# A mixture-of-experts layer behind attention: expert outputs weighed in the turned layout, gates spread by DMA, sums on GpSimd, half of the rounding on ScalarE

## The chip, the cores and the metric

The kernel runs on the 8 cores of one Trainium2 chip. Each core computes two of the sixteen sequences and no core waits for another. The metric is device microseconds of the slowest core, as the median of three runs. Engines are named as in the profile: PE is TensorE (PEld its weight loads), DVE is VectorE, ACT is ScalarE, POOL is GpSimd, SP is the queue that issues most DMAs.

## The reference

Sixteen sequences of 256 tokens with 128 features pass one layer: attention with 16 heads and relative positions, residual and layer norm, then a mixture of 8 experts of which every token keeps its two with the largest gate scores, residual and layer norm again.

```python
x = L0_attn_w
x = _layernorm(x + _L0_attn_ref(x, Wq, Wk, Wv, Wr, u_bias, v_bias))
# _L0_ffn_ref:
gate_scores = softmax(x @ Wg + bg)
topk_scores, topk_idx = top_k(gate_scores, 2)
h = relu(einsum('bnd,edf->ebnf', x, W1) + b1)        # 8 experts, 128 -> 512
eo = einsum('ebnf,efd->ebnd', h, W2) + b2            # 512 -> 128
output = sum(topk_scores * eo[topk_idx])
x = _layernorm(x + output)
```

## The kernel before

**Stages.** A core holds 512 tokens in four tiles of 128. The attention runs in 16 steps `s`; the score work of a step on PE is `content(s)` (L410), `turn_probs(s-2)` (L442) and `relative(s)` (L427). After every four steps a part is complete: `value_products` (L458), `turn_heads` (L470) and, on DVE, `norm_heads` (L709). Parts 0 and 1 make the first 256 tokens ready, parts 2 and 3 the others.

**Experts.** The 512 tokens are two passes of 256. A pass is 8 experts times 4 chunks of 128 hidden units, so 64 chunks `n` in all. `hidden(n)` is three matmuls of 256 columns (L590 to L592: high and low parts of tokens and weights stand in for full precision). ACT adds the bias and takes the relu (`h_full`, L1046), DVE rounds that to `h_high` (L856), and POOL subtracts to get `h_low` (L300); DVE does that subtraction for every fourth chunk (`by_dve`). `expert_out(m)` (L604, L605, L607) is three more matmuls, six chunks behind (`LAG_Y`), the last of them on `h_low`. When an expert's four chunks are in PSUM, ACT adds `b2` (`copy_expert`, L1032), PE turns the result into token rows with two transposes (`turn_expert`, L614), and DVE multiplies by the gate and adds to the tokens (`add_expert`, L868).

**Order.** Every engine runs its own instructions in the order in which they are written, and semaphores hold it where data is not there yet. PE's loop over `n` issues `hidden(n)`, then special steps at fixed `n` (`AT_TURN`, `AT_VALUES` and so on), then `expert_out(n - 6)`. ACT and DVE run the same loop with their own work. In the attention, ACT's step `s` is: copy the turned probabilities, perhaps a rounding of expert weights (the tables `AHEAD_OF_EXPS` and `BEHIND_EXPS` say which), `take_exps(s)`, and where a layer norm needs it `take_root`, a square root with another function table. `h_full` has five buffers, so ACT's chunk `n` waits for the subtraction of chunk `n - 5`. PSUM has three or four banks for hidden chunks, so `hidden(n)` waits until ACT has read the chunk that was in its bank.

**First pass.** The tokens of pass 0 are normalised while the attention still runs on the others: `add_residual(0)` and `take_root(1)` at step 11, `turn_tokens(0)` on PE behind `relative(13)`, `logits(0)` behind `relative(14)`.

```python
LAG_Y = 6
LOW_BY_DVE = 4
Y_BANK, YT_BANK, XT_BANK = (3, 5), 4, 7
def by_dve(n):
    return n % LOW_BY_DVE == 1
```

## Time and profile before

| | us |
|---|---|
| three runs | 145.75, 145.84, 146.06 |
| median | 145.84 |
| the profiled execution | 146.06 |
| its span, core 5, the slowest | 144.3 |
| spans of the eight cores | 143.1 to 144.3 |
| PE busy | 136.8 (95% of the span) |
| DVE, ACT, POOL busy | 104.4, 99.0, 74.2 |
| mean granted clock of TensorE, core 5 | 0.986 of full speed |

The span runs from the first to the last instruction of the slowest core; 1.8 us of the execution lie outside it. A row's "idle before" is idle time of that engine just before the instruction, with what ended it.

### The profile page before, as it was taken

What the parts mean: (1) busy time and instruction counts of PE and PEld (TensorE: products, weight loads), DVE (VectorE), ACT (ScalarE), POOL (GpSimd) and SP (SyncE); (2) the same over time, 40 slices, a digit from 0 to 9 for tenths busy, and PEclk for the clock granted to TensorE, in tenths of its full rate; (3) what the DMA queues carried; (4) which work ended last, traced back from release to release, by engine and by line L of the source; (5) the groups of instructions that cost most, each with busy time, mean ns of one, the idle gap of its engine ahead of it and who ended that gap; (6) DMA issues with size and microseconds to landing.
All of it is one profiled execution on the core that took longest, in us unless ns stands there. A gap on an engine that the chain in (4) does not pass through costs nothing.

```text
span 144.3 us, 5063 instructions; the slowest of 8 cores (143.1 to 144.3 us)
## 1 busy us (share of the span) xinstructions
PE 136.8 (95%) x2088; PEld 121.2 (84%) x2088; DVE 104.4 (72%) x242; ACT 99.0 (69%) x229; POOL 74.2 (51%) x81
## 2 busy tenths in 40 slices
PE   7999999999999999999999999999999999999940
PEld 7475768779878989989899898999989999999920
DVE  0087996578349483577936779886997999989952
ACT  4178975998548766487994586469749777796510
POOL 8100532356196939539063016666666677866730
PEclk9999999999999999999999999999999999999995
DMA  4997000022222530000000000000000000001001
GB/s 124 201 327 240 17 5 5 0 80 73 74 72 81 133 90 5 7 0 5 0 5 5 0 0 7 2 5 0 0 2 5 0 0 0 5 0 39 2 0 36
DMA packets 7335, 5.95 MB, mean 41 GB/s; under 512 B 656, under 2 KB 6032, under 8 KB 7312
## 3 DMA queue, kind: packets, MB, share of 16 engines
q1 hardware_dynamic: 7024, 5.23, 12.7%
q10 hardware_dynamic: 288, 0.39, 1.0%
q8 instruction: 16, 0.26, 0.9%
q14 instruction: 7, 0.06, 0.1%
HBM read 5.36 MB, written 0.26 MB: 39 GB/s over the span
## 4 chain that ended last, share of the span: by engine, by line
PE 84%; DVE 7%; issue 4%; ACT 2%; POOL 1%; DVEq 0%; ACTq 0%
PE ps L427 21%; PE ps L410 12%; PE ps L442 10%; PE ps L458 5%; PE ps L590 4%; PE ps L592 4%; PE ps L607 4%; PE ps L591 4%; PE ps L604 4%; PE ps L605 3%; DVE h_high L856 3%; PE ps L366 3%; PE ps L495 3%; PE ps L614 2%; DVE x_sb L868 2%
## 5 line engine op out<-in xcount | busy, mean ns | idle before, releaser
L300 POOL TENSOR_TENSOR h_low<-h_full,h_high 128x256 fp32r<-128x256 f32 x48 | 36.0, 769 | 22.6 <-DVE h_high L856 22.6
L1046 ACT ACTIVATE h_full<-ps,small 128x256 f32<-128x256 f32 x64 | 29.0, 477 | 12.1 <-PE ps L592 11.0
L974 ACT ACTIVATE probs<-ps,neg_max 128x256 f32<-128x256 f32 x64 | 25.1, 479 | 12.6 <-DVE neg_max L804 12.5
L427 PE MATMUL ps<-table,rel_rows 128*32 128x4 f32 (+60 forms) x1024 | 32.3, 275 | 0.3 <-issue 0.3
L427 PEld LDWEIGHTS ps<-table,rel_rows 128*32 128x32 f32 x1024 | 25.0, 110 | 6.3 <-issue 2.4
L804 DVE TENSOR_REDUCE neg_max<-ps 128x4 f32<-128x1024 f32 x15 | 18.4, 1224 | 11.9 <-PE ps L427 11.8
L856 DVE CAST h_high<-h_full 128x256 fp32r<-128x256 f32 x64 | 22.0, 369 | 3.5 <-ACT h_full L1046 3.3
L279 POOL TENSOR_TENSOR key_rows<-q_key,first_in 128x1024 fp32r<-128x1024 f32 x7 | 14.4, 2060 | 15.0 <-DVE q_key L662 15.0
L410 PE MATMUL ps<-keys,key_rows 128*128 128x256 f32 x128 | 19.5, 295 | 0.0
L590 PE MATMUL ps<-xh,w1h 128*128 128x256 f32 x64 | 19.3, 301 | 0.0
L410 PEld LDWEIGHTS ps<-keys,key_rows 128*128 128x128 f32 x128 | 16.3, 189 | 3.3 <-issue 2.9
L604 PE MATMUL ps<-h_high,w2h 128*128 128x256 f32 x64 | 18.5, 289 | 0.0
L607 PE MATMUL ps<-h_low,w2h 128*128 128x256 f32 x64 | 18.2, 284 | 0.3 <-POOL h_low L300 0.3
L605 PE MATMUL ps<-h_high,w2l 128*128 128x256 f32 x64 | 17.9, 280 | 0.0
L591 PE MATMUL ps<-xl,w1h 128*128 128x256 f32 x64 | 17.9, 280 | 0.0
L592 PE MATMUL ps<-xh,w1l 128*128 128x256 f32 x64 | 17.9, 280 | 0.0
L707 DVE COPY probsT<-ps 128x512 f32<-128x512 f32 x17 | 11.5, 684 | 7.9 <-PE ps L458 5.8
L350 POOL TENSOR_TENSOR w2l<-raw,w2h 128x512 fp32r<-128x512 f32 x8 | 10.1, 1281 | 13.8 <-ACT w2h L962 13.8
L442 PE MATMUL ps<-later,probs 128*128 128x128 f32 x128 | 16.6, 273 | 0.0
L350 POOL TENSOR_TENSOR w1l<-raw,w1h 128x512 fp32r<-128x512 f32 x8 | 10.2, 1280 | 12.0 <-ACT w1h L962 12.0
L442 PEld LDWEIGHTS ps<-later,probs 128*128 128x128 f32 x128 | 14.3, 141 | 0.2
L607 PEld LDWEIGHTS ps<-h_low,w2h 128*128 128x128 f32 x64 | 12.0, 188 | 0.6 <-POOL h_low L300 0.5
(88 smaller groups left out, 232.5 us busy)
## 6 DMA issues: line engine op xcount, KB each, us to landing
raw<-W_dram SPq DMA_DIRECT2D x16, 256.0 KB, 6.2
table_sb<-table_in_dram SPq DMA_DIRECT2D x1, 320.5 KB, 6.3
wT_sb<-wT_dram ACTq DMA_DIRECT2D x1, 256.0 KB, 3.7
wtok_sb<-w_tok_dram SPq DMA_DIRECT2D x1, 256.0 KB, 7.8
out_dram<-out_sb SPq DMA_DIRECT2D x2, 128.0 KB, 1.8
first_in<-queries_in_dram SPq DMA_DIRECT2D x1, 152.0 KB, 3.5
later<-later_in_dram ACTq DMA_DIRECT2D x1, 128.0 KB, 6.5
small<-small_in_dram SPq DMA_DIRECT2D x1, 24.0 KB, 5.4
```

The lines of the kernel that those rows point to most:

```text
L300: return engine.tensor_tensor(h_low[:, n % HBUF, :], h_full[:, n % FBUF, :], h_high[:, n % HBUF, :].bitcast(F32), ALU.subtract)
L410: nc.tensor.matmul(ps[:, bank, cols], rows.rearrange("p i h b -> p (i h b)"), keys[:, sg, k, :], start=k == 0 and t % 2 == 0, stop=False)
L427: last = nc.tensor.matmul(ps[g * STRIP:g * STRIP + n * SR, bank, cols.start + j0:cols.start + j1], lhs, table[:, sg, window:window + j1 - ...
L442: last = nc.tensor.transpose(ps[:, T_BANK + jh, t * P:(t + 1) * P], probs[:, e % 2, t, jh * P:(jh + 1) * P], ident)
L590: nc.tensor.matmul(o, w1h[:, e, part], xh[:, half, :], start=True, stop=False)
L591: nc.tensor.matmul(o, w1h[:, e, part], xl[:, half, :], start=False, stop=False)
L592: nc.tensor.matmul(o, w1l[:, e, part], xh[:, half, :], start=False, stop=True).then_inc(h_done, 1)
L604: nc.tensor.matmul(o, high, h_high[:, m % HBUF, :], start=c == 0, stop=False)
L607: nc.tensor.matmul(o, high, h_low[:, m % HBUF, :], start=False, stop=c == FC - 1).then_inc(h_used, 1)
L856: nc.vector.tensor_copy(h_high[:, n % HBUF, :], h_full[:, n % FBUF, :]).then_inc(h_high_done, 1)
L974: last = nc.scalar.activation(probs[:, s % 2, t, :], ps[:, bank, cols], ACT.Exp, bias=neg_max[:, s % 2, t:t + 1], scale=1.0)
L1046: nc.scalar.activation(h_full[:, n % FBUF, :], ps[:, h_bank(n), 0:PTOK], ACT.Relu, bias=b1_sb[:, n % CHUNKS:n % CHUNKS + 1], scale=1.0).th ...
```

## The change

**Weighing.** The expert output stays in the turned layout (features on partitions, tokens along the row). There a token's gate is no scalar of a partition, so the gates have to lie in every partition: `turn_gates` (PE) turns the gates, `copy_gate_rows` (ACT) copies them to `gate_rows` [8, 256], SP writes these to DRAM and reads them back into all 128 partitions, in two halves of four experts (`gate_all`). One instruction of DVE, `weigh_expert`, then adds `b2` and multiplies by the gate, from PSUM.

**Summing.** POOL adds up the first six experts of a pass in `y_sum` (`sum_expert`, five additions), and PE turns that sum once. The last two experts of a pass (`ALONE`) are turned by themselves. So a pass has three turns (`turn_output`) and three additions to the tokens (`add_output`) in place of eight each. `copy_expert`, `turn_expert` and `add_expert` are gone.

**Rounding.** For even chunks ACT makes `h_high` itself, by a second relu from PSUM (`by_act`, `high_part`); DVE rounds the odd ones.

**Gates.** Two exps with a running sum in place of one exp, a subtraction and a sum; the sort and the match are kept.

**Places.** In the attention each `turn_heads` and `norm_heads` goes one step forward, `add_residual(0)` and `take_root(1)` from step 11 to 10, `turn_tokens(0)` and `logits(0)` to steps 12 and 13, roundings of weights 11 and 12 one step or place back. In the expert loop most places go forward (`AT_...`).

```diff
+HIGH_BY_ACT = 2
-        Y_BANK, YT_BANK, XT_BANK = (3, 5), 4, 7
-        FIRST_H_BANK, BETWEEN_H_BANK, H_BANK = (0, 1, 6), (0, 1, 2), (0, 1, 2, 6)
+        Y_BANK, YT_BANK, LATE_BANK, XT_BANK, GT_BANK = (3, 4, 7), 5, 5, (7, 5), (6, 5)
+        FIRST_H_BANK, BETWEEN_H_BANK, H_BANK = (0, 1, 7), (0, 1, 2), (0, 1, 2, 6)
...
-        AT_TURN, AT_VALUES, AT_HEADS, AT_RESIDUAL, AT_ROOT, AT_NORMALISE = 4, 8, 10, 11, 14, 17
-        AT_XT, AT_SPLIT, AT_LOGITS, AT_EXP = 22, 24, 27, 28
-        OUT_MOMENTS = CHUNKS + LAG_Y + 3 + 2 * FC
+        AT_TURN, AT_VALUES, AT_HEADS, AT_RESIDUAL, AT_ROOT, AT_NORMALISE = 4, 7, 9, 10, 12, 14
+        AT_XT, AT_SPLIT, AT_LOGITS, AT_EXP = 18, 20, 25, 27
+        AT_GATES = {26: 0, 29: 1, 30: 2, 31: 3}
+        AT_GATE_ROWS = 37
+        ALONE = 2
+        SUMS = E - ALONE - 1
+        AT_TURN_Y = {CHUNKS + LAG_Y: (0, 0), CHUNKS + LAG_Y + 2: (0, 1), CHUNKS + LAG_Y + 5: (0, 2),
+                     ALL_CHUNKS + LAG_Y - 3: (1, 0), ALL_CHUNKS + LAG_Y - 1: (1, 1)}
+        LATE_WEIGH = FC
+        OUT_MOMENTS = CHUNKS + LAG_Y + 8
...
+        def weigh_at(k):
+            return (k + 1) * FC + LAG_Y + (LATE_WEIGH if k % E < E // 2 else 0)
+        def by_act(n):
+            return n % HIGH_BY_ACT == 0
...
+                    sp.wait_ge(gate_rows_done, half + 1)
+                    sp.dma_start(rows_dram[half], gate_rows[:, half, :]).then_inc(rows_stored, 16)
+                    sp.wait_ge(rows_stored, 16 * (half + 1))
+                    for first in (0, E // 2):
+                        some = slice(first, first + E // 2)
+                        sp.dma_start(gate_all[:, half, some].rearrange("p e t -> p (e t)"),
+                                     rows_dram[half, some].rearrange("e t -> (e t)").partition_broadcast(P)).then_inc(
+                                         gates_spread[first > 0], 16)
...
+                def sum_expert(k):
+                    half, e = k // E, k % E
+                    pool.wait_ge(y_weighed, k + 1)
+                    nc.gpsimd.tensor_tensor(y_sum[:, half, :], y_sum[:, half, :], y_sb[:, k % 2, :],
+                                            ALU.add).then_inc(y_summed, 1)
+                    pool.wait_ge(y_summed, half * SUMS + e)
+                for n in range(ALL_CHUNKS + LAG_Y):
+                    if n < ALL_CHUNKS and not by_dve(n):
+                        wait_high(pool, n)
+                        pool.wait_ge(h_full_done, n + 1)
                         low_part(nc.gpsimd, n).then_inc(low_by_pool, 1)
+                    for k in range(ALL_EXPERTS):
+                        if n == weigh_at(k) + 1 and 0 < k % E <= SUMS:
+                            sum_expert(k)
...
+                def turn_output(half, stage):
+                    k = half * E + SUMS + stage
+                    if stage == 0:
+                        pe.wait_ge(y_summed, (half + 1) * SUMS)
+                    else:
+                        pe.wait_ge(y_weighed, k + 1)
+                    if half or stage:
+                        pe.wait_ge(y_added, half * (ALONE + 1) + stage)
+                    src = y_sb[:, k % 2, :] if stage else y_sum[:, half, :]
...
+                    nc.vector.scalar_tensor_tensor(dst, ps[:, Y_BANK[k % len(Y_BANK)], 0:PTOK], b2_sb[:, e:e + 1],
+                                                   gate_all[:, half, e, :], ALU.add, ALU.mult).then_inc(y_weighed, 1)
...
-                    if s == LAST_PART - 1:
+                    if s == LAST_PART - 2:
                         take_root(1)
-                    if s == LAST_PART + 1:
-                        round_tokens(0)
...
+                def high_part(n):
+                    if n >= HBUF:
+                        act.wait_ge(h_used, n - HBUF + 1)
+                    nc.scalar.activation(h_high[:, n % HBUF, :], ps[:, h_bank(n), 0:PTOK], ACT.Relu,
+                                         bias=b1_sb[:, n % CHUNKS:n % CHUNKS + 1], scale=1.0).then_inc(high_by_act, 1)
```

How the order on the engines moves is shown for three places.

ACT in the attention, steps 10 to 12, before (`L974` is the exps of a step, `L951` the copy of the turned probabilities, `L962` a rounding of weights, `L983` the root):

```order
L974 ACTIVATE probs<-ps,neg_max 128x256 x4
L962 CAST w2h<-raw 128x512
L951 COPY probsT<-ps 128x8x64
L962 CAST w2h<-raw 128x512
L974 ACTIVATE probs<-ps,neg_max 128x256 x4
L983 ACT_TABLE_LOAD
L983 ACTIVATE root<-mv,eps 128x2
L951 COPY probsT<-ps 128x8x64
L974 ACT_TABLE_LOAD
L974 ACTIVATE probs<-ps,neg_max 128x256 x4
```

and now (`L1064`, `L1041`, `L1052`, `L1073` are the same four):

```order
L1064 ACTIVATE probs<-ps,neg_max 128x256 x4
L1073 ACT_TABLE_LOAD
L1073 ACTIVATE root<-mv,eps 128x2
L1041 COPY probsT<-ps 128x8x64
L1064 ACT_TABLE_LOAD
L1064 ACTIVATE probs<-ps,neg_max 128x256 x4
L1052 CAST w2h<-raw 128x512
L1041 COPY probsT<-ps 128x8x64
L1052 CAST w2h<-raw 128x512
L1064 ACTIVATE probs<-ps,neg_max 128x256 x4
```

The root stands behind the exps of step 10, where it stood behind those of step 11, and two roundings of weights stand behind it that stood ahead of it.

POOL at the end of the second pass, now (`L336` is the subtraction for `h_low`, `L405` the sum; before, all 48 subtractions stood in one row with nothing between them):

```order
L336 TENSOR_TENSOR h_low<-h_full,h_high 128x256 x15
L405 TENSOR_TENSOR y_sum<-y_sum,y_sb 128x256
L336 TENSOR_TENSOR h_low<-h_full,h_high 128x256 x3
L405 TENSOR_TENSOR y_sum<-y_sum,y_sb 128x256
L336 TENSOR_TENSOR h_low<-h_full,h_high 128x256 x3
L405 TENSOR_TENSOR y_sum<-y_sum,y_sb 128x256 x2
L336 TENSOR_TENSOR h_low<-h_full,h_high 128x256 x3
L405 TENSOR_TENSOR y_sum<-y_sum,y_sb 128x256
```

The last sum stands behind the subtraction of the last chunk, 63; the first of the five stands behind that of chunk 51.

PE at the end, before: chunks 62 and 63 of `expert_out` with the turns of the last two experts (`L614`):

```order
L607 MATMUL ps<-h_low,w2h 128x256
L614 MATMUL ps<-later,y_sb 128x128 x2
L604 MATMUL ps<-h_high,w2h 128x256
L605 MATMUL ps<-h_high,w2l 128x256
L607 MATMUL ps<-h_low,w2h 128x256
L614 MATMUL ps<-later,y_sb 128x128 x2
```

and now (`L677`, `L678`, `L680` are `expert_out`, `L696` is `turn_output`), chunks 60 to 63:

```order
L680 MATMUL ps<-h_low,w2h 128x256
L696 MATMUL ps<-later,y_sum 128x128 x2
L677 MATMUL ps<-h_high,w2h 128x256
L678 MATMUL ps<-h_high,w2l 128x256
L680 MATMUL ps<-h_low,w2h 128x256
L677 MATMUL ps<-h_high,w2h 128x256
L678 MATMUL ps<-h_high,w2l 128x256
L680 MATMUL ps<-h_low,w2h 128x256
L696 MATMUL ps<-later,y_sb 128x128 x2
L677 MATMUL ps<-h_high,w2h 128x256
L678 MATMUL ps<-h_high,w2l 128x256
L680 MATMUL ps<-h_low,w2h 128x256
```

The turn of the sum stands ahead of the last three chunks of `expert_out`, and a second turn ahead of the last one.

## Rows read from the trace of the kernel before

**Rows 1.** Busy us (and instructions) of PE, PEld, DVE, ACT, POOL; clock, DMA share, GB/s
```profile
82.60:134.70 52.10, 51.48 (x492) 50.80 (x484) 46.86 (x145) 39.10 (x90) 33.12 (x45) 1.00 0.02 5
134.70:144.30 9.60, 4.02 (x29) 3.24 (x27) 5.24 (x20) 1.75 (x5) 2.89 (x4) 0.79 0.05 14
```

**Rows 2.** Chain that ended last: start, us, what
```profile
126.80 0.22 PE ps L614 x2
...
129.85 0.22 PE ps L614 x2
```

**Rows 3.** Timeline of PE, the tail: start, us, instruction, idle before
```profile
134.60 0.28 PE L592 MATMUL ps<-xh,w1l 128*128 128x256 f32 x1
...
138.20 0.38 PE L607 MATMUL ps<-h_low,w2h 128*128 128x256 f32 x1
139.15 0.44 PE L614 MATMUL ps<-later,y_sb 128*128 128x128 f32 x2 [0.57 <-ACT y_sb L1032]
```

**Rows 4.** Timeline of ACT around the root of pass 0's output
```profile
126.27 1.28 ACT L983 ACT_TABLE_LOAD   x1
...
127.76 0.82 ACT L1046 ACTIVATE h_full<-ps,small 128x256 f32<-128x256 f32 x2
128.48 0.47 ACT L1032 ACTIVATE y_sb<-ps,small 128x256 f32<-128x256 f32 x1
```

**Rows 5.** Groups by line: busy us, mean ns, idle before and its releaser
```profile
L300 POOL TENSOR_TENSOR h_low<-h_full,h_high 128x256 fp32r<-128x256 f32 x48 | 36.0, 769 | 22.6 <-DVE h_high L856 22.6
```

**Rows 6.** DMA issues: KB each, median us from issue to landing
```profile
raw<-W_dram SPq DMA_DIRECT2D x16, 256.0 KB, 6.2
```

**Rows 7.** Timeline of DVE, steps 10, 11 and 13 of the attention
```profile
61.30 1.22 DVE L679 TENSOR_TENSOR rel_rows<-q_rel,first_in 128x1024 f32<-128x1024 f32 x1
62.43 0.68 DVE L707 COPY probsT<-ps 128x512 f32<-128x512 f32 x1
...
65.29 0.25 DVE L713 RECIPROCAL recip<-ps 128x16 f32<-128x16 f32 x1
...
66.83 0.30 DVE L730 BATCH_NORM_AGGREGATE mv<-stats 128x2 f32<-128x6 f32 x2
...
75.92 0.41 DVE L754 TENSOR_TENSOR xl<-ps,xh 128x256 fp32r<-128x256 f32 x1
```

**Rows 8.** Timeline of ACT, steps 11 to 13 of the attention
```profile
67.21 1.28 ACT L983 ACT_TABLE_LOAD   x1 [0.23 <-DVE mv L730]
...
68.70 0.56 ACT L951 COPY probsT<-ps 128x512 f32<-128x512 f32 x1
69.29 1.28 ACT L974 ACT_TABLE_LOAD   x1
70.58 1.57 ACT L974 ACTIVATE probs<-ps,neg_max 128x256 f32<-128x256 f32 x4
72.03 0.63 ACT L962 CAST w2h<-raw 128x512 fp32r<-128x512 f32 x1
72.53 0.61 ACT L951 COPY probsT<-ps 128x512 f32<-128x512 f32 x1
...
75.16 0.39 ACT L987 CAST xh<-ps 128x256 fp32r<-128x256 f32 x1
```

**Rows 9.** Timeline of PE: turned probabilities of step 12, tokens behind step 13
```profile
65.45 1.03 PE L442 MATMUL ps<-later,probs 128*128 128x128 f32 x8
...
72.32 0.44 PE L477 MATMUL ps<-later,x_sb 128*128 128x128 f32 x2
72.51 1.20 PE L410 MATMUL ps<-keys,key_rows 128*128 128x256 f32 x8
```

**Rows 10.** Timeline of POOL: subtractions without a gap
```profile
124.35 2.24 POOL L300 TENSOR_TENSOR h_low<-h_full,h_high 128x256 fp32r<-128x256 f32 x3 [0.56 <-DVE h_high L856]
127.75 2.23 POOL L300 TENSOR_TENSOR h_low<-h_full,h_high 128x256 fp32r<-128x256 f32 x3 [1.16 <-DVE h_high L856]
```

**Rows 11.** Timeline of DVE: its own subtraction, beside an idle and a busy POOL
```profile
114.42 0.42 DVE L300 TENSOR_TENSOR h_low<-h_full,h_high 128x256 fp32r<-128x256 f32 x1
...
123.23 0.84 DVE L300 TENSOR_TENSOR h_low<-h_full,h_high 128x256 fp32r<-128x256 f32 x1
```

More of the change, by code:

```diff
@@ L462, in value_products, with turn_heads @@
                     last.then_inc(pv_done, 1)
-                def turn_heads(part):
+                def turn_heads(part, bank=OT_BANK):
                     pe.wait_ge(o_copied, part + 1)
@@ L487, in logits, with turn_gates @@
                     for b in range(NB):
-                        last = nc.tensor.matmul(ps[:, XT_BANK, b * E:(b + 1) * E], xfull[:, half, b * P:(b + 1) * P],
+                        last = nc.tensor.matmul(ps[:, XT_BANK[half], b * E:(b + 1) * E], xfull[:, half, b * P:(b + 1) * P],
                                                 wg_sb[:], start=True, stop=True)
                     last.then_inc(logits_done, 1)
+                def turn_gates(half):
+                    pe.wait_ge(gates_made, half + 1)
+                    for b in range(NB):
+                        last = nc.tensor.transpose(ps[0:E, GT_BANK[half], b * P:(b + 1) * P], gate[:, half, b, 0:E],
+                                                   ident)
+                    last.then_inc(gates_turned, 1)
+                LAST_PART = STEPS - PART_STEPS
                 pe.wait_ge(warm_zeroed, 1)
@@ L862, in add_expert @@
                     half, e = k // E, k % E
-                    dve.wait_ge(y_turned, k + 1)
-                    for b in range(NB):
-                        t = half * NB + b
-                        if e >= 1:
-                            dve.wait_ge(y_added, (k - 1) * NB + b + 1)
-                        nc.vector.scalar_tensor_tensor(x_sb[:, t, :], ps[:, YT_BANK, b * P:(b + 1) * P],
-                                                       gate[:, half, b, e:e + 1], x_sb[:, t, :], ALU.mult,
-                                                       ALU.add).then_inc(y_added, 1)
@@ L872, in _ @@
-                for n in range(ALL_CHUNKS + LAG_Y + 3):
-                    if n < ALL_CHUNKS:
+                    dve.wait_ge(h_used, (k + 1) * FC)
+                    if e % (E // 2) == 0:
+                        dve.wait_ge(gates_spread[e // (E // 2)], 16 * (half + 1))
+                    dst = y_sb[:, k % 2, :] if e else y_sum[:, half, :]
+                    if e >= 3:
+                        dve.wait_ge(y_summed, half * SUMS + e - 2)
+                    if half and e in (1, 2):
+                        dve.wait_ge(y_turned, ALONE + 1)
@@ L874, in _ @@
+                for n in range(ALL_CHUNKS + LAG_Y):
+                    if n < ALL_CHUNKS and not by_act(n):
                         high_part(n)
-                    if n == 1:
-                        norm_heads(PARTS - 2)
                     if n == AT_TURN:
@@ L887, in _ @@
                     if n in AT_GATES:
-                        gates(*AT_GATES[n])
-                    m = n - LAG_Y
-                    if m >= FC + 2 and (m - 2) % FC == 0:
-                        add_expert((m - 2) // FC - 1)
+                        gates(1, AT_GATES[n])
+                    for k in range(ALL_EXPERTS):
+                        if n == weigh_at(k):
+                            weigh_expert(k)
+                    if n in AT_ADD_Y:
+                        add_output(*AT_ADD_Y[n])
                     if n == OUT_MOMENTS:
-                        dve.wait_ge(y_added, E * NB)
+                        dve.wait_ge(y_added, ALONE + 1)
                         moments(x_sb, 0)
@@ L986, in round_tokens, with copy_gate_rows @@
                     act.wait_ge(x_turned, half + 1)
-                    nc.scalar.copy(xh[:, half, :], ps[:, XT_BANK, 0:PTOK]).then_inc(x_high, 1)
+                    nc.scalar.copy(xh[:, half, :], ps[:, XT_BANK[half], 0:PTOK]).then_inc(x_high, 1)
                 def gate_exps(half):
                     act.wait_ge(shifted, half + 1)
-                    nc.scalar.activation(gate[:, half, :, 0:E], logit[:, half], ACT.Exp).then_inc(exp_gates, 1)
+                    for b in range(NB):
+                        last = nc.scalar.activation(gate[:, half, b, 0:E], logit[:, half, b, :], ACT.Exp,
+                                                    bias=red[:, b:b + 1], scale=1.0, accum_out=gate_sum[:, b:b + 1])
+                    last.then_inc(exp_gates, 1)
+                def copy_gate_rows(half):
+                    act.wait_ge(gates_turned, half + 1)
+                    nc.scalar.copy(gate_rows[:, half, :], ps[0:E, GT_BANK[half], 0:PTOK]).then_inc(gate_rows_done, 1)
                 LAST_PART = STEPS - PART_STEPS
                 for s in range(STEPS - 1):
+                    if s == LAST_PART + 2:
+                        gate_exps(0)
                     if s >= LAG_T:
```

220 lines of the change are left out of this document (123 added, 97 removed).

## The prediction

> **What bounds the kernel now.** I read the busy times by stretch first, then the chain of waits, then the timelines of single engines at the places that the change moves. The expert loop runs from 82.6 us to the last matmul of `hidden` at 134.72 us (134.60 plus one issue interval of 0.12) [rows 1, 3]. Call that end H. In those 52.10 us PE is busy 51.48 us, at the full granted clock, while ACT has 13 us and POOL 19 us to spare [rows 1]. So until H the kernel is PE's instruction stream, and only what shortens that stream, or holds it, is worth anything. Behind H it is another matter: PE works 4.02 us of 9.60 us [rows 1], and what ends last there are short chains through ACT, DVE and POOL.
>
> PE's stream is regular: the turns of two experts in succession stand 3.05 us apart, 0.22 us of it for the two transposes [rows 2], so a chunk (six matmuls) takes 2.83 / 4 = 0.707 us, and 0.35 us for its `expert_out` half. The last `expert_out` ends at 138.58 us, H + 3.86, and the last turn starts 0.57 us later [rows 3].
>
> **The sum is made against** the profiled execution, 146.06 us with a span of 144.3 us; it lies 0.22 us above the median of 145.84 us, so I add the difference to the median.
>
> **What PE saves.** Before H 13 turns of experts are issued and after the change three turns of sums and two of gates, all of two transposes: 8 x 0.22 = 1.76 us less. `turn_heads` and the turn of the tokens only change places. The rest of what the change takes from DVE (32 roundings, 32 additions to the tokens) and from ACT (16 copies) is not on this path.
>
> **What ACT takes over** is costed at nothing, and PE is the cover. Successive relus start 0.36 us apart, whatever the 0.47 us of one [rows 4], so three for two chunks are 1.08 us of PE's 1.41 us, and in all 16 x 0.36 = 5.8 us come on top of 39.10 busy us out of 52.10 [rows 1]. Without that cover (ACT late by two chunks at a table load) it would cost tenths at a time; I put 0.5 us for the places where the new order meets an engine that is behind: the turn of pass 1's tokens four chunks earlier, and the first sum's turn, which waits for ACT's copy of the gate rows at chunk 37. Bounds: 0 and 1.2 us.
>
> **The gates by DMA.** The second pass's rows leave at chunk 38 and PE needs the first weighed result at chunk 50: 12 x 0.707 = 8.5 us for a store and a load of half the gates (512 KB). A load of 256 KB took 6.2 us from issue to landing with others beside it [rows 6]; two such in a row are 12.4 us, late by 4; one and a short store would be in time. Below nothing there is nothing to gain. I take in time, since the queue is empty then, and keep 1.5 us in the range.
>
> **The step that moves in the attention.** In steps 10 and 11 two things come forward by one step, and a value product, the spreading of the relative rows and the norm now meet in step 10. DVE's norm of the heads must follow the spread that starts at 61.30, so it starts at 62.43 [rows 7]. From that norm to the variance it took 66.83 + 0.30 - 65.29 = 1.84 us [rows 7], so the variance is there at 64.27. ACT waits for it with the root (before, the load came right behind the variance too: the 0.23 us of idle time [rows 8]), and from the load to the start of the copy behind it 1.49 us pass, the copy takes 0.56 us [rows 8]: 64.35 + 1.49 + 0.56 = 66.40. That copy, of step 9's probabilities, is what PE's next turn of probabilities needs, and PE is there at 65.45 [rows 9] (the 0.4 us of the heads only moved within this stretch). **PE stalls 0.95 us.** Before, the same copy stood ahead of the root. Queued behind it on ACT are the second table load, the exps, three roundings of weights and the rounding of the tokens. By the start-to-start times (0.59, 1.29, 1.45, 0.50 [rows 8], a rounding ahead of a copy or exps 0.5 each) the rounding of the tokens starts at about 73.1, and from there to DVE's last split it takes 75.92 + 0.41 - 75.16 = 1.17 us [rows 7, 8]: 74.3 us. PE wants the logits behind `relative(13)`, at 72.32 + 0.2 (the tokens' turn [rows 9]) + 0.95 = 73.5. **A second stall of 0.8 us.** Together 1.75 us; I take 1.6, with 0.5 and 2.2 as bounds, since eight steps stand behind the second.
>
> **The tail.** POOL now carries five sums in the last 13 chunks, and PE's turn of the sum stands ahead of the last three `expert_out`. From chunk 51 to 63 POOL has ten subtractions and five sums. Without a gap one takes 2.23 / 3 = 0.74 us [rows 10]; with five waits on its own result, each taken as the 0.08 us from DVE's variance (66.83 + 0.30) to ACT's load at 67.21 [rows 7, 8], that is 11.5 us. The first can start about 1.1 us behind its matmul (an estimate: a relu of 0.47 us [rows 4], a rounding of the same length at most and two such hops), and chunk 51 lies 12 x 0.707 = 8.5 us ahead of H. So the last sum is ready at H - 8.5 + 1.1 + 11.5 = **H + 4.1**. It can be later: the output root of pass 0 now stands behind chunk 48, right ahead of this stretch. The load and the root held ACT 1.49 us (126.27 to 127.76 [rows 4]), and POOL ran dry for 1.16 us there [rows 10]; that idle time cost nothing before, and is lost now. With it and the mean of 0.769 us [rows 5] (15 x 0.03) it is H + 5.7. I take H + 4.8. PE reaches the turn at H + 1.4 (four `expert_out`) and waits; then 0.22 + 0.70 + 0.22 + 0.35 of work and 0.26 us until the last result: H + 6.55, where it was H + 3.86. **2.7 us later.** Behind it, DVE's weighing from PSUM takes the place of ACT's copy, and one addition that of two: 0.15 us less.
>
> The Trainium skill ("ScalarE: Activation LUTs", What ACT_TABLE_LOAD costs) counts some 1.38 us of draining beside 1.28 us of load at every switch. By it the root would hold ACT 1.4 us longer and the sum be ready at H + 6.2. In this trace the load takes 1.28 us and the next relu starts 1.49 us after it began [rows 4], so nothing of that drain is seen, and I leave it out.
>
> **The sum.** -1.76 (turns) + 0.5 (small waits) + 1.6 (attention) + 2.7 (tail) - 0.15 = +2.9 us: 148.7 us.
>
> **The rivals.**
> - *The attention hides its move.* If ACT's root finds its variance earlier than I reckon, both stalls go, and the tail alone stays: 147.1 us. For it: PE was never held in this stretch before. Against: the spread of 1.13 us stands ahead of the norm, by the order.
> - *Faster: the sums fit beside the subtractions.* PE isn't held at the turn of the sum if the 15 operations are done by H + 1.4, that is in 8.8 us, 0.59 us each. Then the last `expert_out` ends at H + 3.15, 0.7 us earlier than now: -1.76 + 0.5 + 1.6 - 0.7 - 0.15 = -0.5, 145.3 us; with the attention hidden too, 143.7 us. For it: POOL has 19 us to spare over the loop, and spans on POOL are rough in this profile. Against: 48 subtractions with a mean of 0.769 us [rows 5], and the shortest runs at 0.74 us [rows 10].
> - *Slower still: DVE and POOL keep each other out.* A subtraction on DVE took 0.42 us and, beside a busy POOL, 0.84 us [rows 11]. In the last 13 chunks POOL has no gap, and nine operations of DVE read what POOL reads; if each costs POOL 0.2 us as well, the sum is ready 1.8 us later: 150.5 us. For it: the doubled row. Against: POOL's own 0.74 us in that very stretch [rows 10]. The Trainium skill ("SBUF — State Buffer", SBUF: two separate sides) has the two engines share one port pair under an exclusive lock that the loser waits for, which is this rival; the DVE rows agree with it, the POOL rows show little of it.
> - *No change*, where a part of each gain and loss cancels: 145.8 us.
>
> **How the numbers follow.** Forecast 0.48, attention hidden 0.16, sums that fit 0.22, each other's way 0.09, no change 0.05. A measurement of this kernel can tell some 0.2% (0.3 us) from no change. Faster: 0.22; same: 0.05; slower: 0.48 + 0.16 + 0.09 = 0.73. The forecast's own bounds (attention 0.5 to 2.2, sum at H + 4.1 to H + 5.7, small waits 0 to 1.2) give 146.3 to 150.9 if all fell together, and 147.6 to 149.8 for most of it. The range of 8 in 10 leaves out half of the faster case and the slowest: 144.6 to 149.9.
>
> **What would show it.** Right: PE idle about 1 us ahead of the turned probabilities of step 12, released by ACT's copy, and again ahead of the first logits, released by DVE; POOL without a gap from chunk 51 on; PE idle over 2 us ahead of the turn of `y_sum`, released by POOL; some 8 x 0.22 us less of transposes before H. Wrong: POOL's operations at 0.6 us or gaps between them in the last chunks, a root on ACT that waits for nothing in step 10, or PE waiting at chunk 50 for weighed results, which would put the DMA in the place of the sums.

## The result and the profile after

The changed kernel takes 156.1 us, beside 146.06 us for the kernel before on the same chip (medians of five runs each; one of the changed kernel's, at 169.89 us, is not in the ratio): a ratio of 1.0684, with an interval of 1.0664 to 1.0704. Forecast were 148.7 us and a range of 144.6 to 149.9. The sign came out; the loss is 10.0 us instead of 2.9, outside the range. The profiled execution took 156.07 us, with a span of 154.3 us on core 2, from which the rows of the changed kernel come.

Four stretches of PE's records tell where it lies: attention (from the value products of step 10 to the first `hidden`), loop (to the end H of the last `hidden`), tail (to PE's last instruction) and what follows. Medians of the eight cores in us:

| | attention | loop | tail | behind | sum |
|---|---|---|---|---|---|
| before | 26.23 | 52.14 | 4.88 | 4.70 | 87.95 |
| after | 28.67 | 55.70 | 9.12 | 4.63 | 98.12 |
| difference | +2.44 | +3.56 | +4.24 | -0.07 | +10.17 |
| forecast | +1.6 | -1.26 | +2.55 (with what is behind) | | +2.9 |

In some executions on some chips, cores were granted only about 0.82 of TensorE's clock over the whole span and set the time, so that kernels are compared there by the median span of the other cores, called undisturbed: 143.6 us for the kernel before beside `e1` to `e4` and `e9` to `e12`, 144.0 us beside `e5` to `e8`, and 154.2 us for the changed kernel beside `e9` to `e12`. Medians of whole executions there, from which nothing is concluded, are 169.70 us for `e10_after_again`, 169.54 for `e11_keep_clock_again`, 168.14 for `e12_pool_sums_spread_again`, and 163.69 for `e9_spread_and_mended` beside 164.51 for the kernel before.

Busy times by stretch of the changed kernel; the columns are those of [rows 1]:

```profile
84.31:140.00 55.69, 51.07 (x473) 48.89 (x465) 38.98 (x98) 44.85 (x113) 38.53 (x52) 1.00 0.13 42
140.00:145.00 5.00, 1.83 (x14) 1.43 (x12) 2.17 (x5) 0.81 (x3) 4.84 (x7) 0.89 0.00 0
145.00:150.00 5.00, 3.72 (x15) 3.03 (x15) 1.75 (x4) 0.00 (x0) 0.16 (x1) 0.50 0.00 0
```

In the loop on core 2 PE is now idle for 4.6 us where it was for 0.6 [rows 1], and it has hardly less to do (51.07 us for 51.48). In the tail POOL is busy for 4.84 of five microseconds while PE works 1.83 us, and then TensorE's clock stands at 0.50, the lower of its two levels.

The timeline of PE, every wait of over 0.3 us from step 10 to H:

```profile
65.79 1.06 PE L501 MATMUL ps<-later,probs 128*128 128x128 f32 x8 [0.90 <-issue]
73.84 0.58 PE L547 MATMUL ps<-small,xfull 128*128 128x8 f32 x4 [0.95 <-DVE xl L837]
87.74 1.09 PE L501 MATMUL ps<-later,probs 128*128 128x128 f32 x8 [0.32 <-ACT probs L1064]
101.21 0.44 PE L536 MATMUL ps<-later,x_sb 128*128 128x128 f32 x2 [0.54 <-DVE x_sb L821]
116.56 0.38 PE L555 MATMUL ps<-later,gate 128*8 128x128 f32 x2 [0.45 <-DVE gate L868]
119.12 0.41 PE L696 MATMUL ps<-later,y_sum 128*128 128x128 f32 x2 [1.47 <-ACT gate_rows L1088]
121.83 0.41 PE L696 MATMUL ps<-later,y_sb 128*128 128x128 f32 x2 [0.88 <-DVE x_sb L956]
124.73 0.41 PE L696 MATMUL ps<-later,y_sb 128*128 128x128 f32 x2 [0.36 <-DVE x_sb L956]
136.35 0.39 PE L677 MATMUL ps<-h_high,w2h 128*128 128x256 f32 x1 [0.48 <-DVE y_sb L947]
```

The first two are the stalls that the forecast placed in the attention. The first row names no releaser ("issue" is time in which the profile shows nothing that the engine waited for), but ACT's copy of the turned probabilities runs from 65.12 to 65.69, and PE goes on 0.10 us behind it. The four from 116.56 to 124.73 stand within seven chunks (37 to 43) and make 3.16 us. ACT, POOL and DVE around them:

```profile
116.57 0.48 ACT L1139 ACTIVATE h_full<-ps,small 128x256 f32<-128x256 f32 x1 [1.01 <-POOL h_low L336]
...
118.26 0.47 ACT L1139 ACTIVATE h_full<-ps,small 128x256 f32<-128x256 f32 x1 [0.85 <-POOL h_low L336]
118.63 0.34 ACT L1088 COPY gate_rows<-ps 8x256 f32<-8x256 f32 x1
...
120.29 0.47 ACT L1139 ACTIVATE h_full<-ps,small 128x256 f32<-128x256 f32 x1 [0.58 <-PE ps L662]
```

```profile
115.75 0.73 POOL L336 TENSOR_TENSOR h_low<-h_full,h_high 128x256 fp32r<-128x256 f32 x1 [1.31 <-DVE h_high L930]
116.43 0.87 POOL L405 TENSOR_TENSOR y_sum<-y_sum,y_sb 128x256 f32<-128x256 f32 x1
117.38 3.83 POOL L336 TENSOR_TENSOR h_low<-h_full,h_high 128x256 fp32r<-128x256 f32 x5
```

```profile
113.95 0.52 DVE L857 TENSOR_TENSOR gate<-gate,gate_sum 128x16 f32<-128x16 f32 x1
...
114.98 0.49 DVE L947 SCALAR_TENSOR_TENSOR y_sb<-ps,small,gates_area 128x256 f32<-128x256 f32 x1
115.38 0.28 DVE L930 CAST h_high<-h_full 128x256 fp32r<-128x256 f32 x1
...
115.99 0.52 DVE L868 TENSOR_TENSOR gate<-gate,rest 128x16 f32<-128x16 f32 x1
...
116.74 0.84 DVE L336 TENSOR_TENSOR h_low<-h_full,h_high 128x256 fp32r<-128x256 f32 x1
...
120.79 0.56 DVE L930 CAST h_high<-h_full 128x256 fp32r<-128x256 f32 x1 [0.47 <-ACT h_full L1139]
121.28 0.41 DVE L956 TENSOR_TENSOR x_sb<-x_sb,ps 128x256 f32<-128x256 f32 x1
```

Read it backwards. PE's turn of the sum wants the bank that the turned gates lie in, so ACT's copy of them at 118.63; that copy stands behind `h_full` of chunk 37, and this waits for a free buffer, so for POOL's subtraction. POOL is late twice: it ran dry for 1.31 us until DVE's rounding at 115.38, which stands behind steps of the routing (from 113.95 on) and a weighing (114.98), and then it has a sum to make at 116.43. While PE waits, it issues no `hidden`, and now the wait feeds itself: ACT waits for PE at 120.29, DVE's rounding waits for ACT at 120.79, DVE's addition to the tokens stands behind that rounding at 121.28, and PE's next turn, which needs the bank that the addition reads, waits for it until 121.83.

The tail, on PE and on POOL:

```profile
139.87 0.28 PE L662 MATMUL ps<-xh,w1l 128*128 128x256 f32 x1
...
143.17 0.38 PE L680 MATMUL ps<-h_low,w2h 128*128 128x256 f32 x1 [1.73 <-POOL h_low L336]
145.22 0.69 PE L696 MATMUL ps<-later,y_sum 128*128 128x128 f32 x2 [1.66 <-POOL y_sum L405]
...
147.83 0.41 PE L680 MATMUL ps<-h_low,w2h 128*128 128x256 f32 x1
148.83 0.69 PE L696 MATMUL ps<-later,y_sb 128*128 128x128 f32 x2 [0.58 <-DVE y_sb L947]
```

```profile
132.33 0.74 POOL L336 TENSOR_TENSOR h_low<-h_full,h_high 128x256 fp32r<-128x256 f32 x1 [1.15 <-ACT h_high L1128]
...
137.41 0.92 POOL L405 TENSOR_TENSOR y_sum<-y_sum,y_sb 128x256 f32<-128x256 f32 x1
...
140.60 1.71 POOL L405 TENSOR_TENSOR y_sum<-y_sum,y_sb 128x256 f32<-128x256 f32 x2
142.40 2.09 POOL L336 TENSOR_TENSOR h_low<-h_full,h_high 128x256 fp32r<-128x256 f32 x3
144.44 0.72 POOL L405 TENSOR_TENSOR y_sum<-y_sum,y_sb 128x256 f32<-128x256 f32 x1
```

H is 139.99. The last sum ends at 145.16, H + 5.17, and PE's wait for POOL comes in two pieces, ahead of the last matmul of chunk 60 and ahead of the turn. The last `expert_out` ends at 148.24, H + 8.25, where it was H + 3.86 [rows 3]. From the turn to that end 3.02 us pass, and the forecast had 1.75: matmuls follow each other at 0.21 us instead of 0.12.

### The profile page after: what moved, and what is told of

It is laid out like the page before. It is cut to its first block, busy times and chain, and to the rows that moved or that the text cites. A ratio compares the mean times of both kernels' runs of the same rounds, so it can differ in the third digit from the quotient of the medians.

```text
span 154.3 us, 5054 instructions; the slowest of 8 cores (153.5 to 154.3 us)
## 1 busy us (share of the span) xinstructions
PE 136.9 (89%) x2072; PEld 120.4 (78%) x2072; DVE 97.6 (63%) x196; ACT 104.7 (68%) x253; POOL 82.5 (53%) x91
## 4 chain that ended last, share of the span: by engine, by line
PE 52%; POOL 14%; ACT 13%; issue 9%; DVE 5%; DMA 4%; SPq 0%; POOLq 0%; DVEq 0%; ACTq 0%
PE ps L486 16%; POOL h_low L336 9%; PE ps L469 9%; PE ps L501 7%; PE ps L517 5%; ACT h_full L1139 5%; POOL y_sum L405 4%; DMA table_sb<-table_in_dram 4%; ACT probs L1064 3%; ACT h_high L1128 2%; PE ps L696 2%; PE ps L425 2%; PE ps L677 1%; PE ps L680 1%; PE ps L678 1%
## 5 line engine op out<-in xcount | busy, mean ns | idle before, releaser
L336 POOL TENSOR_TENSOR h_low<-h_full,h_high 128x256 fp32r<-128x256 f32 x48 | 35.9, 766 | 20.2 <-ACT h_high L1128 13.6
L1064 ACT ACTIVATE probs<-ps,neg_max 128x256 f32<-128x256 f32 x64 | 25.1, 478 | 12.9 <-DVE neg_max L876 12.9
L486 PE MATMUL ps<-table,rel_rows 128*32 128x222 f32 (+58 forms) x1024 | 31.9, 275 | 0.0
L303 POOL TENSOR_TENSOR key_rows<-q_key,first_in 128x1024 fp32r<-128x1024 f32 x7 | 15.2, 2169 | 14.7 <-DVE q_key L748 14.7
L930 DVE CAST h_high<-h_full 128x256 fp32r<-128x256 f32 x32 | 13.5, 428 | 14.6 <-ACT h_full L1139 14.6
L680 PE MATMUL ps<-h_low,w2h 128*128 128x256 f32 x64 | 18.5, 289 | 1.7 <-POOL h_low L336 1.7
L677 PE MATMUL ps<-h_high,w2h 128*128 128x256 f32 x64 | 19.6, 306 | 0.5 <-DVE y_sb L947 0.5
L660 PE MATMUL ps<-xh,w1h 128*128 128x256 f32 x64 | 18.6, 290 | 0.1
L678 PE MATMUL ps<-h_high,w2l 128*128 128x256 f32 x64 | 18.5, 289 | 0.0
L1128 ACT ACTIVATE h_high<-ps,small 128x256 fp32r<-128x256 f32 x32 | 15.3, 478 | 0.0
```

The costliest lines, as they stand in the source:

```text
L336: return engine.tensor_tensor(h_low[:, n % HBUF, :], h_full[:, n % FBUF, :], h_high[:, n % HBUF, :].bitcast(F32), ALU.subtract)
L486: last = nc.tensor.matmul(ps[g * STRIP:g * STRIP + n * SR, bank, cols.start + j0:cols.start + j1], lhs, table[:, sg, window:window + j1 - ...
L660: nc.tensor.matmul(o, w1h[:, e, part], xh[:, half, :], start=True, stop=False)
L677: nc.tensor.matmul(o, high, h_high[:, m % HBUF, :], start=c == 0, stop=False)
L678: nc.tensor.matmul(o, low, h_high[:, m % HBUF, :], start=False, stop=False)
L680: nc.tensor.matmul(o, high, h_low[:, m % HBUF, :], start=False, stop=c == FC - 1).then_inc(h_used, 1)
```

## The experiments

The theory after the result: three separate losses, each by an order of instructions (root ahead of a copy; PE's turns too close behind work that ACT, POOL and DVE still have to do; POOL's sums ahead of the end), and a fourth, the clock that falls while PE waits. Rivals stand in each expectation.

**The root behind the copy** (`e1_root_behind_copy`):

```diff
-        AHEAD_OF_EXPS = {4: 1, 6: 4, 7: 6, 8: 7, 9: 9, 10: 10, 12: 12, 13: 14, 14: 15}
-        BEHIND_EXPS = {2: 0, 4: 2, 5: 3, 6: 5, 8: 8, 11: 11, 12: 13}
+        AHEAD_OF_EXPS = {4: 1, 6: 4, 7: 6, 8: 7, 9: 9, 10: 10, 13: 12, 14: 14}
+        BEHIND_EXPS = {2: 0, 4: 2, 5: 3, 6: 5, 8: 8, 11: 11, 13: 13, 14: 15}
...
+                    if s == LAST_PART - 1:
+                        take_root(1)
...
-                    if s == LAST_PART - 2:
-                        take_root(1)
```

> The changed kernel with ACT's order in the attention altered alone: the root of step 10 goes behind the copy of step 9's probabilities, and the roundings of weights 12 and 13 behind the rounding of the tokens. Theory (the two stalls of 0.90 and 0.95 us in the attention are ACT's queue behind the root): the first goes, the second shrinks to about 0.3, so the expert loop starts 1.5 us earlier and the kernel takes 154.6 us against 156.1. Rival (POOL sets the end anyway, whenever the loop starts): the loop starts earlier, but the time stays at 155.8 to 156.3.

Measured: 155.37 us, ratio 1.0643 [1.0601, 1.0686]; attention 27.45 instead of 28.67 us, loop and tail unchanged (55.69, 9.19), spans 153.0 for 154.2. PE's first stall is gone, and of the second this is left:

```profile
72.87 0.58 PE L547 MATMUL ps<-small,xfull 128*128 128x8 f32 x4 [0.25 <-DVE xl L837]
```

So the stalls in the attention are ACT's order around the root (its place, and that of the roundings moved with it), and by the spans the 1.2 us saved there stay saved until the end. The time fell by 0.7 us, half of the 1.5 expected, with an interval of about 0.6 us to either side.

**The sums on VectorE** (`e2_sums_on_dve`): the call leaves POOL's loop for DVE's, and the addition is DVE's.

```diff
-                    for k in range(ALL_EXPERTS):
-                        if n == weigh_at(k) + 1 and 0 < k % E <= SUMS:
-                            sum_expert(k)
...
+                        if n == weigh_at(k) + 1 and 0 < k % E <= SUMS:
+                            sum_expert(k)
```

> The changed kernel with the ten sums done by DVE in place of POOL, at the same chunks. Theory (POOL's queue is what makes the gate rows late at chunk 37, holds PE twice in the tail and so lets TensorE's clock fall): the wait for the gate rows falls from 1.5 us to under 0.5, the two waits of 1.7 us in the tail to under 0.6 together, the granted clock of the tail stays at its upper level while PE works, and the time is 149 to 151 us. Rival 1 (PE's turns wait for DVE's additions and for the gates by DMA, whoever sums): the stretch of chunks 37 to 43 stays as long and only the tail shortens: 151 to 153 us. Rival 2 (DVE becomes the engine that is late): 153 us or more.

Measured: 152.39 us, ratio 1.0449 [1.0396, 1.0502]; tail 6.09 instead of 9.12, loop 54.98 instead of 55.70. PE's waits at the three places:

```profile
118.68 0.41 PE L685 MATMUL ps<-later,y_sum 128*128 128x128 f32 x2 [0.73 <-ACT gate_rows L1087]
121.64 0.41 PE L685 MATMUL ps<-later,y_sb 128*128 128x128 f32 x2 [1.13 <-DVE x_sb L953]
...
143.34 0.44 PE L685 MATMUL ps<-later,y_sum 128*128 128x128 f32 x2 [1.56 <-DVE y_sum L944]
```

Rival 1 came: the tail shortens, and the cluster at chunks 37 to 43 stays. POOL's sums are 3.0 us of the tail, the fall of the clock behind them included. Of the cluster they are little: the wait for the gate rows is halved, and the next one grows by 0.25. That leaves the order as the cause to be tried.

**The clock kept up** (`e3_keep_clock`, and again as `e11_keep_clock_again` beside `e10_after_again`, the changed kernel unaltered):

```diff
+                def keep_busy():
+                    pe.wait_ge(h_full_done, ALL_CHUNKS - 3)
+                    for _ in range(14):
+                        nc.tensor.matmul(ps[:, 0, 0:PTOK], w1h[:, 0, 0:P], xh[:, 0, :], start=True, stop=True)
...
+                    if m == ALL_CHUNKS - 4:
+                        keep_busy()
...
+                    if n == ALL_CHUNKS + LAG_Y - 3:
+                        keep_busy()
```

> The changed kernel with 14 matmuls on a bank that nobody reads any more, put into each of PE's two waits in the tail (ahead of the last matmul of chunk 60 and ahead of the turn of the sum). They add nothing to the result. Theory (the clock falls in the 4 us in which PE does next to nothing, and the last three chunks and three turns then run at half speed): the last sum is ready as before, some 5.2 us behind the last hidden matmul, the granted clock of the last work is the upper level, and the time is 154.2 us, 1.9 us less than 156.1. Rival (the last chunks are slow because of their own waits on DVE and POOL): 155.8 to 156.4 us.

> The changed kernel unaltered, on the same chip as the runs sent with it, as the base for the next two. Expected: 156.1 us, ratio 1.068, attention 28.7, loop 55.7, tail 9.1.

> The kernel of e3_keep_clock (28 matmuls on nobody's data put into TensorE's two long waits behind the last hidden matmul), on the same chip as the changed kernel. Theory (the last matmuls at 1.2 GHz cost 1.0 us, as the tails of e3_keep_clock showed): tail 8.1 instead of 9.1 and a time 0.7 to 1.0 us under e10_after_again's. Rival (the shorter tail is no shorter time): the same time as e10_after_again, within 0.3 us.

The stretch 143.00 to 148.25, of the changed kernel and of `e3_keep_clock` (clock behind POOL's column):

```profile
143.00:148.25 5.25, 3.42 (x14) 2.92 (x14) 0.84 (x2) 0.00 (x0) 2.16 (x4) 0.59 0.00 0
```

```profile
143.00:148.25 5.25, 4.66 (x36) 4.00 (x34) 1.82 (x5) 0.00 (x0) 2.93 (x5) 1.00 0.00 0
```

The tail is 8.12 us on every undisturbed core of both runs, where the changed kernel has 9.12 (8.8 to 9.5 on its eight cores) and, in its second run, 9.2 to 9.6. From the start of the sum's turn to the end of the last `expert_out` it is 1.81 us on each of these cores, where the changed kernel has 2.30 to 3.04; the sum itself is ready no earlier (H + 5.24). The median span falls from 154.2 to 153.0 and 153.3 us. The time doesn't: 156.01 us, ratio 1.0704 [1.0653, 1.0755], so the 1.9 us expected of it did not come. Outside the span lie 2.1 to 2.5 us in `e3_keep_clock`, 1.8 us in the kernel before, and 1.8 to 2.0 us in `e11_keep_clock_again`, which is the same kernel; why isn't known. So the clock's share is shown for the tail (1.0 us by the medians) and the span, not for the time.

**ScalarE's rounding alone** (`e4_act_rounds_alone`): the kernel before, with the second relu for even chunks.

```diff
+HIGH_BY_ACT = 2
...
-                    if n < ALL_CHUNKS:
+                    if n < ALL_CHUNKS and not by_act(n):
                         high_part(n)
...
+                        if by_act(n):
+                            high_part(n)
```

> The kernel before with one part of the change alone: ACT makes h_high of even chunks by a second relu from PSUM, DVE that of odd ones. Theory (PE bounds the loop, ACT and DVE both have time): 145.7 to 146.4 us against 146.06. Rival (ACT, with 32 operations more and its 16 copies of expert outputs still there, falls behind at the table loads and holds PE): 147 us or more.

Measured: 146.32 us, ratio 1.0042 [1.0014, 1.0071]. Loop 52.18, as before; tail 4.35 instead of 4.88; median span 143.1 for 143.6. The time is 0.4% longer, as here too more lies outside the span (2.2 to 3.2 us). Inside it the rounding costs nothing and gives half a microsecond in the tail.

**The turns spread** (`e5_dve_sums_spread_turns` is e2 with this; `e6_pool_sums_spread_turns` and `e12_pool_sums_spread_again` are the changed kernel with it):

```diff
-        AT_TURN_Y = {CHUNKS + LAG_Y: (0, 0), CHUNKS + LAG_Y + 2: (0, 1), CHUNKS + LAG_Y + 5: (0, 2),
+        AT_TURN_Y = {CHUNKS + LAG_Y + 1: (0, 0), CHUNKS + LAG_Y + 5: (0, 1), CHUNKS + LAG_Y + 9: (0, 2),
...
-        AT_ADD_Y = {CHUNKS + LAG_Y + 2: (0, 0), CHUNKS + LAG_Y + 4: (0, 1), CHUNKS + LAG_Y + 7: (0, 2),
+        AT_ADD_Y = {CHUNKS + LAG_Y + 2: (0, 0), CHUNKS + LAG_Y + 6: (0, 1), CHUNKS + LAG_Y + 10: (0, 2),
...
-        OUT_MOMENTS = CHUNKS + LAG_Y + 8
+        OUT_MOMENTS = CHUNKS + LAG_Y + 11
```

> The kernel with the sums on DVE, and the three turns of the first pass's output moved from chunks 38, 40 and 43 to 39, 43 and 47 (their additions to 40, 44 and 48, the norm behind them by three chunks). Theory (what is left of the stalls between chunks 37 and 47 is PE's order: a turn placed too soon behind ACT's copy of the gate rows and behind DVE's addition): the waits of 0.73, 1.13 and 0.36 us go, the loop shrinks from 54.98 to 53.0 us, and the time is 150.4 us against 152.4. Rival (DVE is late by itself, so PE waits for it wherever the turn stands): 152 us or more.

> The changed kernel, sums on POOL, with the same three turns moved as in the run beside it. Theory (two causes that add up: POOL's late subtractions hold ACT, and the turns stand too soon): the waits of 0.88 and 0.36 us for DVE's additions go, and of the 1.47 us for the gate rows 0.7 us, the loop shrinks from 55.7 to about 53.9 us, the tail stays at 9.1 us, 154.3 us. Rival (all of it is POOL's lateness, which only shows elsewhere when the turn moves): 156 us.

> The kernel of e6_pool_sums_spread_turns (the changed kernel with the turns of pass 0's outputs at chunks 39, 43 and 47 instead of 38, 40 and 43, and their additions after them), on the same chip as the changed kernel. Theory (the cluster of waits at chunks 37 to 43 costs 2.7 us with the sums on GpSimd, and nothing takes it up again): loop 53.0, time 2.2 to 2.9 us under e10_after_again's, about 153.5. Rival (GpSimd falls behind by as much as TensorE gains, and the end waits longer): time within 1 us of e10_after_again's.

Measured by undisturbed cores, over the kernel before on the same chip: e5 147.75 us (16 cores), 3.75 us over it, where e2 had 150.0 and 6.4; e6 151.85 (42 cores) and e12 151.55 (16 cores), 7.9 over it, where the changed kernel has 154.2 and 10.6. The loop of e5 is 51.3 us on both undisturbed cores of its profile (e2: 54.98), that of e6 53.02 (after: 55.70). PE's waits of over 0.3 us from chunk 37 on in e6, core 4:

```profile
116.19 0.38 PE L555 MATMUL ps<-later,gate 128*8 128x128 f32 x2 [0.45 <-DVE gate L868]
117.86 0.39 PE L680 MATMUL ps<-h_low,w2h 128*128 128x256 f32 x1 [0.33 <-POOL h_low L336]
...
140.34 0.38 PE L680 MATMUL ps<-h_low,w2h 128*128 128x256 f32 x1 [1.86 <-POOL h_low L336]
142.39 0.44 PE L696 MATMUL ps<-later,y_sum 128*128 128x128 f32 x2 [1.66 <-POOL y_sum L405]
```

The cluster is gone but for the wait for the gates at 116.19, with the same work on every engine: 2.7 us of the loop with the sums on POOL, 3.7 with them on DVE. One chunk more for the first turn and four instead of two or three between the turns were all it lacked. A part comes back in the tails. e6's is 9.60 us, 0.2 to 0.5 more than the changed kernel's two runs have, as the rival has it in part. e5's is 6.70 us on one of its undisturbed cores and 7.93 on the other, where e2 has 6.09: the sum is ready 0.6 us later behind H, and on the second core the clock fell besides. So of e5's 3.7 us, some 2.7 are left by the spans.

**The output root at the end** (`e8_root_at_end`), out of the last chunks in which POOL has no slack:

```diff
-        OUT_ROOT = OUT_MOMENTS + 2
-        OUT_NORMALISE = OUT_MOMENTS + 5
+        OUT_ROOT = ALL_CHUNKS - 1
+        OUT_NORMALISE = ALL_CHUNKS + LAG_Y - 1
```

> The changed kernel with the root of the first pass's output moved from behind chunk 48 to behind chunk 63 on ACT, and the normalisation that needs it to the end of DVE's loop. Theory (the 1.5 us that the root holds ACT there come straight on top of POOL's unbroken queue): POOL's idle time of 1.15 us ahead of the last stretch goes, the last sum is ready at about 4.0 us behind the last hidden matmul in place of 5.2, and the time is 154.9 us. Rival (the queue on POOL is set by its own 15 operations and by DVE's, the idle time is made up): 156 us.

Measured: spans of 152.75 us (16 undisturbed cores), 8.75 us over the kernel before on the same chip, for 10.6. The last `hidden` and the turn of the sum on core 1, whose H is 138.91:

```profile
138.79 0.28 PE L662 MATMUL ps<-xh,w1l 128*128 128x256 f32 x1
...
141.75 0.38 PE L680 MATMUL ps<-h_low,w2h 128*128 128x256 f32 x1 [1.39 <-POOL h_low L336]
143.79 0.44 PE L696 MATMUL ps<-later,y_sum 128*128 128x128 f32 x2 [1.66 <-POOL y_sum L405]
```

It starts at H + 4.9 instead of H + 5.2 on all four undisturbed cores, not at the H + 4.0 expected, and the loop is 0.87 us shorter on three of them. The root at chunk 48 cost POOL the 1.15 us of idle time at 132.33, and about as much comes back, most of it in the loop. The normalisation on DVE (1.48 us) moved with the root, and PE's wait of 0.48 us at 136.35, which DVE ended, is gone too; how much each of the two is worth wasn't separated.

**Everything together** (`e7_best_order`, then `e9_spread_and_mended`): e5 with the root behind the copy, the sums right behind their weighing, and pass 1's tokens a little later. e7 also moved the weighings of experts 2 and 3 of each pass:

```diff
-        AT_XT, AT_SPLIT, AT_LOGITS, AT_EXP = 18, 20, 25, 27
+        AT_XT, AT_SPLIT, AT_LOGITS, AT_EXP = 20, 22, 25, 27
-        LATE_WEIGH = FC
+        LATE_WEIGH = 4, 4, 2, 0, 0, 0, 0, 0
```

> The kernel with the sums on DVE and spread turns, and besides: the root behind the copy of step 9's probabilities, the rounding of weight 11 back in step 10 and those of 12 to 15 behind the rounding of the tokens; the turn of the second half's tokens two chunks later; experts 2 and 3 of a pass weighed two and four chunks earlier, each sum right behind its weighing. Theory (every stall seen has a cause in the order, so with the order mended only PE's saving is left): attention 27.0 us from the value products of step 10 to the first expert matmul against 28.67, loop 51 us, tail under 5.2 us, 145.0 to 146.5 us. Rival (DVE, which now does the sums as well, is the bound at the end of the second pass): 147 to 149 us.

```diff
-        AT_XT, AT_SPLIT, AT_LOGITS, AT_EXP = 18, 20, 25, 27
-        AT_GATES = {26: 0, 29: 1, 30: 2, 31: 3}
+        AT_XT, AT_SPLIT, AT_LOGITS, AT_EXP = 19, 21, 26, 28
+        AT_GATES = {27: 0, 30: 1, 31: 2, 32: 3}
...
-                        if n == weigh_at(k) + 1 and 0 < k % E <= SUMS:
+                        if n == weigh_at(k) and 0 < k % E <= SUMS:
```

> The sums on VectorE, the turns of pass 0's outputs four chunks apart, the root of content(1) behind the copy of its step with the softmax tables put back to keep the same content ahead, the last sums right behind their weighing, and pass 1's tokens turned, split and routed one chunk later. Theory (the loss is the sum of three separate losses, each with its own mend): attention 27.1 us (as in e7_best_order, on every core), first to last hidden matmul 50.8 (e5_dve_sums_spread_turns had 51.3 on its two undisturbed cores, of which 0.53 is TensorE's wait for VectorE's tokens at chunk 18), tail 5.8, out 4.65: 88.35 against 87.95 in the kernel before, so 146.0 to 147.0 us, ratio about 1.003. Rival (VectorE is the bound with the sums on it, and a wait that is mended turns up at the next place, as in e7_best_order): loop 52.5 or more, 148 us or more.

Measured by undisturbed cores: e7 146.5 us (32 cores; its fastest execution took 148.47 us), e9 145.65 us (28 cores). e7's attention is the 27.06 us expected, but its loop (53.21) and its tail (5.76) are longer, and that execution lies in its rival's range. e9's stretches are 27.07, 52.23, 6.06 and 4.66 us: 2.1 more than the kernel before in sum, with a loop between the 50.8 expected and the rival's 52.5. The rivals came in part: a place that was mended opened another, with DVE as what is waited for (core 0):

```profile
100.01 0.39 PE L666 MATMUL ps<-h_high,w2h 128*128 128x256 f32 x1 [0.93 <-DVE y_sum L936]
115.57 0.38 PE L544 MATMUL ps<-later,gate 128*8 128x128 f32 x2 [0.79 <-DVE gate L857]
...
139.25 0.41 PE L685 MATMUL ps<-later,y_sb 128*128 128x128 f32 x2 [0.40 <-DVE x_sb L953]
```

By these spans no version of the change here beats the kernel before. Over it on the same chip, what was lost came back like this: 10.6 us (after), 6.4 (sums on DVE), 3.75 (turns spread), 2.05 (attention, sums and tokens).

## Why the prediction was right and where it was wrong

By the stretches the change costs 7.3 us more than forecast: 3.5 in the small waits, 1.6 in the tail, 1.4 in the turns and 0.8 in the attention.

**What bounds the kernel** held: PE's stream until H, short chains behind it. Each experiment that shortened PE's waits shortened the span.

**The attention** was right in its mechanism. The first stall was 0.90 us (forecast 0.95), the second 0.95 (0.8), both at the instructions named, and both answered to ACT's order in e1. ACT's two rows answer to [rows 8]:

```profile
63.62 1.28 ACT L1073 ACT_TABLE_LOAD   x1 [1.37 <-DVE mv L813]
...
65.12 0.57 ACT L1041 COPY probsT<-ps 128x512 f32<-128x512 f32 x1
```

From the load to the copy 1.50 us pass, as 1.49 did before. The Trainium skill ("ScalarE: Activation LUTs", What ACT_TABLE_LOAD costs) counts 1.38 us of draining at such a switch; nothing of it is seen here either. The stretch grew by 2.44 instead of 1.6 us: 1.85 are the two stalls, 0.36 the turn of part 2's heads, which stood in the loop before (PE only does it earlier, and the whole loses nothing by it), and some 0.2 lie in shorter gaps.

**The small waits were the step that failed most.** "I put 0.5 us for the places where the new order meets an engine that is behind", with 1.2 as the upper bound, "the first sum's turn, which waits for ACT's copy of the gate rows" among them. That place was named and not worked out. In the profile PE's idle time in the loop went from 0.6 to 4.6 us, 4.0 more instead of 0.5; 3.2 of it lie in the cluster at chunks 37 to 43, and e6 got 2.7 back by moving three turns and what stands behind them. The working would have had to follow ACT back to POOL, with `h_full` at most five subtractions ahead and a sum of 0.87 us between two of them, and to see that a single bank passes from the gates to the sum and on to each addition, two or three chunks apart, with DVE's rounding ahead of the addition.

**The turns saved less than 1.76 us.** PE is busy in the loop for 51.07 us after and 51.48 before; in e9 it is 50.10. Of either difference 0.36 are the heads that left. So next to nothing of the 1.76 shows in the changed kernel, and some 1.0 us in e9. Start to start, the first and the last matmul of `expert_out` rose from 0.125 and 0.119 us to 0.133 and 0.122, which makes 0.6 us in 57 chunks; what holds them wasn't separated.

**The tail** had its cause right: POOL's sums, with the root at chunk 48 as a part (e8), and the sum at H + 5.17 inside the bounds of H + 4.1 to H + 5.7. What failed is the step behind it: "then 0.22 + 0.70 + 0.22 + 0.35 of work and 0.26 us" took the durations of the full clock. Those 1.75 us took 3.02. In e3, with the clock kept up, the same work takes 1.81 us, so the forecast had it right for that clock, and the clock is what was missing. That PE would be nearly idle there was in the prediction's own numbers, and so was a granted clock of 0.79 on average behind H [rows 1], a row that stands among its own and wasn't used for this. The Trainium skill ("TensorE: Matmul & The Clock Gate", What's actually happening) has the array fall to 1.2 GHz when it is idle; the 0.50 in the second stretch of the tail agrees.

**The gates by DMA** were in time, as taken. The read into all partitions took less than the bound from [rows 6]:

```profile
gates_area<-rows_dram SPq DMA_DIRECT2D x4, 512.0 KB, 4.7
```

**ACT's rounding at nothing** held (e4), with PE as the cover.

**The rivals.** The attention didn't hide its move, and the sums didn't fit. That DVE and POOL keep each other out came in part, and on both sides. DVE's subtraction took 0.84 us beside POOL (116.74 above) as in [rows 11]. POOL's mean over all 48 stayed:

```profile
L336 POOL TENSOR_TENSOR h_low<-h_full,h_high 128x256 fp32r<-128x256 f32 x48 | 35.9, 766 | 20.2 <-ACT h_high L1128 13.6
```

It is 766 ns for 769 [rows 5], but that mean mixes two cases, before the change as well. Over the eight cores of the changed kernel, POOL's subtraction takes 0.74 us where it overlaps none of DVE's and 0.83 where it does, and its sum 0.73 and 0.85. Such a sum is the one at 137.41 above, 0.92 us long, beside this:

```profile
136.87 0.86 DVE L336 TENSOR_TENSOR h_low<-h_full,h_high 128x256 fp32r<-128x256 f32 x1
```

The sum at 144.44, with DVE idle, takes 0.72 us. Six of POOL's last fifteen operations overlap DVE's subtraction, which adds 0.7 us to the sum on each core, where the rival reckoned with 1.8. The Trainium skill's exclusive lock, which makes one of the two wait ("SBUF — State Buffer", SBUF: two separate sides), is seen here as a price for both: some 0.4 us for DVE and 0.1 us for POOL.

## What to carry to other kernels

Where a reordered instruction of the bounding engine waits for a short operation on another engine, follow that engine's queue back to what holds its buffers, and ask what the wait itself stops: here PE's wait held the matmul that ACT, DVE and then PE's own next turn were waiting for, and 1.5 us became 2.7. Moving work to an engine with 19 us to spare is no gain if the work lies in the stretch whose last result everyone needs; count that engine's operations from the last place where it had slack to the end. And price the work behind a long wait of TensorE at both levels of its clock.
